# Feed-forward head: first tiles' statistics before the taps' chain, the taps' inputs and copies in other buffers

### Which function is being tuned?

```python
x = x + attn_a(layernorm(x), ...)
x = x + ffn(layernorm(x), ...)
x = x + attn_b(layernorm(x), ...)      # a convolution along the rows, with 16 decaying terms, then silu
x = x + ffn(layernorm(x), ...)         # the same weights again

# ffn: 16 experts, 6 for each row, and a shared one
shared_out = silu_and_mul(xf @ shared_w1.T) @ shared_w2.T
logits = xf @ gate_w.T
routing_weights, selected = top_k(softmax(logits), 6)
gate_up = einsum('th,eoh->teo', xf, w1);  act = silu_and_mul(gate_up)
moe_out = einsum('te,tei,ehi->th', combine, act, w2)

# attn_b: the taps of the convolution
p = sigmoid(delta) * sigmoid(alpha);  q = 1 - p
k[d, l] = sum_n p * beta * gamma * sqrt(1/16) * q ** l
```

### What was edited?

`tap_columns` moves on VectorE from ahead of item -10 into item 2, between that item's weight split and the statistics of tile 4. The matmuls of the copies move on TensorE to the start of item 3, and ScalarE's copies out of PSUM into item 3; the copies use PSUM banks 6 and 7 (those of the outputs) instead of 0 and 1. The taps' raw inputs and the triangle lie in `rows` instead of the third `acc` buffer, and the queue no longer waits for the taps before it loads tile 2.

```diff
+        TAPS_AT = 2
...
-        scratch = acc[:, 2].rearrange("p b e -> p (b e)")
+        scratch = rows[:, 16:20].rearrange("p b e -> p (b e)")
...
             for i in range(2):
                 down_rows(i)
-            sp.wait_ge(s["taps_d"], 1)
-            sp.wait_ge(s["taps_a"], 3)
             load_rows(2)
...
+            def taps_out():
+                for r in range(2):
+                    act.wait_ge(s["taps_p"], r + 1)
+                    act.activation(taps[:, 2 * r:2 * r + 2], psum[:, 6 + r, :].rearrange("p (m e) -> p m e", e=E), ACT.Copy).then_inc(s["taps_a"], 1)
...
             act.activation(ones[:], tri, ACT.Identity, scale=0.0, bias=1.0).then_inc(s["taps_a"], 1)
-            for r in range(2):
-                act.wait_ge(s["taps_p"], r + 1)
-                act.activation(taps[:, 2 * r:2 * r + 2], psum[:, r, :].rearrange("p (m e) -> p m e", e=E), ACT.Copy).then_inc(s["taps_a"], 1)
             act.activation(warm[:, 0:1], warm[:, 0:1], ACT.Silu)
...
+                if n == TAPS_AT + 1:
+                    taps_out()
                 if 0 <= n - 3 < NI and closes(n - 3):
                     output(n - 3)
...
-            tap_columns()
             done = 0
             for n in range(FIRST, END):
...
+                if n == TAPS_AT:
+                    tap_columns()
                 for what, *key in at_dve.get(n, ()):
...
-                        last = pe.matmul(psum[:, r, j * P:(j + 1) * P], ones[:].bitcast(F32), diag[:, lo:lo + P], start=True, stop=True)
+                        last = pe.matmul(psum[:, 6 + r, j * P:(j + 1) * P], ones[:].bitcast(F32), diag[:, lo:lo + P], start=True, stop=True)
...
-                if n == 0:
+                if m == 0:
                     pe.wait_ge(s["wl"], 4)
+                    pe.wait_ge(s["taps_a"], 5)
...
             pe.wait_ge(s["const"], 16)
-            taps_to_all()
-            pe.wait_ge(s["taps_a"], 5)
             for n in range(FIRST, END):
+                if n == TAPS_AT + 1:
+                    taps_to_all()
                 if 0 <= n < NI:
                     gate_up(n)
```

### Where does the old version spend its time?

How to read it: one execution, slowest core, us unless ns; L and a number is a source line. 1 busy time by engine, 2 the same in 40 slices (tenths; PEclk the granted TensorE clock), 3 DMA queues, 4 the chain that set the end, 5 groups by cost and what they waited for, 6 DMA issues and landing times.

```text
span 2140.4 us, 43521 instructions
## 1 busy us (share of the span) xinstructions
PE 1970.3 (92%) x11870; PEld 1385.5 (65%) x11870; DVE 1379.7 (64%) x3810; ACT 1223.1 (57%) x3036; POOL 1111.3 (52%) x1284
## 2 busy tenths in 40 slices
PE   5887999899884999999999999999999599999997
PEld 4434444444433777777777777777777477777775
DVE  4667789687884776444476576655776264666657
ACT  2565576577763565555566565555666355555553
POOL 1434455355672467775320456666566467526535
PEclk9788899799976999999999999999999799999998
DMA  3186796656605655766555565645656466767724
GB/s 115 33 217 139 209 236 140 192 121 109 119 20 137 189 168 175 237 220 192 164 157 160 176 201 179 217 149 166 202 169 215 143 191 219 226 190 237 212 83 131
DMA packets 262463, 361.43 MB, mean 169 GB/s; under 512 B 51552, under 2 KB 226976, under 8 KB 261536
## 3 DMA queue, kind: packets, MB, share of 16 engines
q1 hardware_dynamic: 224608, 256.35, 42.7%
q0 software_dynamic: 36864, 100.71, 14.7%
q10 hardware_dynamic: 768, 1.57, 0.4%
HBM read 209.34 MB, written 180.22 MB: 182 GB/s over the span
## 4 chain that ended last, share of the span: by engine, by line
PE 58%; POOL 3%; DVE 2%; issue 2%; DMA 2%; ACT 1%; SPq 0%; POOLq 0%; DVEq 0%; ACTq 0%
PE ffn_psum L1764 31%; PE ffn_psum L1793 15%; PE ffn_psum L1773 5%; PE ffn_psum L1732 5%; POOL rows L1341 2%; POOL xs L1326 1%; DMA rows<-ys,idx 1%; PE ffn_psum L1745 1%; DMA xin<-xs 0%; PE ffn_psum L1809 0%; DMA xs<-xn,idx 0%; ACT xn L1413 0%; PE ffn_psum L1807 0%; ACT L1394 0%; ACT L1393 0%
## 5 line engine op out<-in xcount | busy, mean ns | idle before, releaser
L1764 PE MATMUL ffn_psum<-w,xt 128*128 (+1 forms) x2152 | 737.0, 465 | 6.8 <-issue 6.3
L1341 POOL DMA_INDIRECT rows<-ys,idx x384 | 374.6, 976 | 323.1 <-DMA ys<-yo 121.8
L1764 PEld LDWEIGHTS ffn_psum<-w,xt 128*128 128x128 f32 x2152 | 367.9, 191 | 135.2 <-issue 20.8
L1366 ACT ACTIVATE sg<-ffn_psum 128x176 f32<-128x176 f32 x602 | 191.0, 317 | 457.0 <-PE ffn_psum L1764 456.9
L1793 PE MATMUL ffn_psum<-wd,ah 128*128 (+1 forms) x1806 | 445.1, 315 | 1.9 <-DVE al L1536 1.7
L1536 DVE TENSOR_TENSOR al<-ffn_psum,ah 128x256 fp32r<-128x256 f32 x602 | 254.4, 423 | 214.7 <-ACT ah L1373 208.1
L470 DVE TENSOR_TENSOR a<-a 128x1024 f32<-128x1024 f32 (+2 forms) x304 | 328.2, 1105 | 91.8 <-ACT a L366 91.4
L366 ACT ACTIVATE a<-attn_psum 128x1024 f32<-128x1024 f32 (+1 forms) x320 | 290.4, 942 | 128.7 <-PE attn_psum L690 128.1
L1326 POOL DMA_INDIRECT xs<-xn,idx x288 | 286.5, 995 | 132.2 <-issue 77.0
L1530 DVE TENSOR_TENSOR ac<-sg,ffn_psum 128x64 f32<-128x64 f32 x602 | 131.4, 218 | 294.1 <-ACT sg L1366 269.2
L1793 PE MATMUL ffn_psum<-wd,al 128*128 (+1 forms) x1204 | 312.8, 281 | 0.0
(11 more groups left out here) (192 smaller groups left out, 2419.6 us busy)
## 6 DMA issues: line engine op xcount, KB each, us to landing
xin<-xs SPq DMA_DIRECT2D x474, 128.0 KB
ys<-yo SPq DMA_DIRECT2D x474, 128.0 KB
acc<-x SPq DMA_DIRECT2D x24, 512.0 KB, 4.3
qt<-by_head SPq DMA_DIRECT2D x42, 256.0 KB, 8.9
kt<-by_head SPq DMA_DIRECT2D x42, 256.0 KB, 8.5
xs<-x SPq DMA_DIRECT2D x3, 2944.0 KB, 20.6
by_head<-sq SPq DMA_DIRECT2D x14, 512.0 KB, 6.0
by_head<-cs SPq DMA_DIRECT2D x14, 512.0 KB, 8.0
```

Source lines behind the costliest of these rows:

```text
L1341: pool.indirect_dma_start(rowset(q, b)[:, k, :], None, ys[g % 3][0:NBK[g] * P, :], bass.IndirectOffsetOnAxis(at, 0)).then_inc(s_rows[j % 4 ...
L1764: last = pe.matmul(GU(n)[:, 0:wide], x[:, k * P:(k + 1) * P], of(k), start=k == 0, stop=k == KE - 1)
```

### How fast was the old version?

| | |
|---|---|
| median of 3 runs | 2140.82 us (2139.65 to 2144.95) |
| the profiled execution | 2142.19 us, span 2140.4 us, mean granted clock 0.948 |
| busy share | PE 92%, DVE 64%, ACT 57%, POOL 52% |
| last matmul of attention begins | 661.35 us |
| first matmul of gate item 0 begins | 687.12 us |
| first matmul of item 8 begins | 697.93 us |
| PE busy in 670 to 680, 680 to 690, 690 to 700 us | 3.75, 3.89, 9.05 us; granted clock 0.50 in each |
| PE busy in 700 to 710 us | 10.00 us; granted clock 0.97 |

### What was predicted before the run?

The feed-forward head was taken as one chain of waits, with TensorE busy nearly always afterwards. Item 3 about 5.6 us later, less a 1.1 us wait falling away, gave net +4.5 us: 2145.3 us, range 2138 to 2151.

### What happened to the run time?

Run time stayed within half a per cent, up by 0.46%.

| | before | changed |
|---|---|---|
| median of 12 runs each, same chip | 2142.92 us (2135.51 to 2149.05) | 2152.33 us (2144.98 to 2159.94) |
| span of the profiled execution | 2140.4 us | 2150.4 us (its own time 2152.24 us) |

The ratio is 1.0046, 95% interval 1.0029 to 1.0063, so 6.2 to 13.5 us slower. (The ratio is estimated from all runs of both kernels; it need not equal the quotient of the medians.) The forecast was 2145.3 us, which is 4.5 us more than the 2140.8 us known then, with a range up to 2151 us.

A forecast was written before the change was run, and what follows sets the result against it.

The forecast's parts named there:

- The cost of the moved work: Ahead of gate item 3: chain 4.33 us on VectorE, then sixteen matmuls 3.75 us on TensorE; item 3 about 5.6 us later.
- a wait for late statistics: Between gate item 3 and the first full item: about 1.1 us of the 6.6 us there would fall away.
- ScalarE's two copies: Taps' copies on ScalarE in the head: 1.2 us, claimed hidden or nearly so.
- The gain of the front: Start of the feed-forward head: VectorE's 3.5 us idle saved at most; second tile's normalisation and first gate item come earlier.
- The slower case of the prediction: Head: weights' rows not landed, front gives only 1 us; longer lower clock costs 2 us more: 2150 us.
- The range: Whole kernel: 2138 to 2151 us around 2145.3 us; slower by over 0.3% given chance 0.28.

### Why was the prediction wrong, and what the loss is?

The main cause of the measured loss of 9.4 us (2142.92 to 2152.33 us, interval of the ratio 1.0029 to 1.0063) is that the taps' chain on VectorE (4.3 us) and the sixteen matmuls that wait for it (3.8 us) were moved from a stretch in which the head was waiting for rows and weights anyway into one in which TensorE's next gate item waits for them. With the chain and the copies put back alone, and the new buffers and banks kept, the kernel took 2142.46 us, where the kernel before had 2141.49 us on that chip (ratio by all runs 0.9999, 0.9979 to 1.0019). The trace shows 7.0 us of the loss in the head. The rest of the difference between the two profiled executions is 2.5 us of attention, which is the same code in both, and 0.5 us from the first full item to the end.

Over the six profiled executions of before, after and the experiments attention ended, by the head's first load, between 662.6 and 667.7 us, so that part is scatter of an execution. Whether the medians' remaining 2.4 us have a cause is not settled; the interval holds 7.0 us. In the twelve runs of the changed kernel the shortest, 2144.98 us, had the highest mean granted clock, 0.947, and the longest, 2159.94 us, the lowest, 0.938; of the kernel before only the profiled execution's clock is known on this chip, 0.948, so the clock's part in the 2.4 us stays open.

Point by point:

- **The cost of the moved work: right.** The prediction had 4.33 us for the chain and 3.75 us for the matmuls, in series ahead of gate item 3. They took 4.34 and 3.78 us, and item 3 began 7.97 us after the chain did. It was right too that 1.1 us comes back before item 8, by the end of a wait for late statistics: +8.12 us at item 3, +7.02 us at item 8. ScalarE's two copies were hidden.
- **The gain of the front: this step failed.** The prediction took the whole of VectorE's idle stretch of 3.5 us ahead of the weights' split (its subtraction of what ScalarE has rounded) as gained, and carried it unchanged to the start of the chain, "Item 3 ... could now begin near 687.9, but VectorE ends item 2's copy and a weight split near 688.8". The size at the front was nearly right. ScalarE, freed of the taps' copies, came to the weights' rounding early and waited 5.55 us for the weights' rows to land, so the second tile's normalisation and gate item 0 came 2.63 us sooner; in three further executions that also had the statistics first, item 0 came 3.0, 3.1 and 3.7 us sooner, so 3.5 lies within what was seen. What failed is the carrying over: the gain did not reach item 2. VectorE does its jobs in a fixed order and has the statistics of tile 3 ahead of the copies of the first logits. It idled 4.17 us for those rows, where it had idled 1.82 us in the kernel before, and the rows were there 22.3 us after the head's first load (22.55 us before). That wait stood in the trace of the kernel before already, and the prediction does not count it. So VectorE was done with item 2's weight split 0.9 us sooner than before, not 3.5, and the net was +7.0 us where the prediction had +4.5.
- **Why the rows come no sooner.** The engine that issues the transfers needs 0.37 to 0.51 us for each, and has 37 of them ahead of tile 3's rows, the head's first load among them: it issues without a break for 18.2 us. In the kernel before, the last of them was out at 683.37 us and the rows' request at 683.98. The wait for the first normalised tile had 0.6 us to give, and no more. Requested ahead of eight weight transfers, in a single run, the same rows were used 2.6 us sooner than in the changed kernel and item 8 began 2.9 us sooner; there the queue stood 1.38 us for the first normalised tile, which is the next limit.
- **The slower case of the prediction** (the weights' rows not landed, so that the front gives only 1 us, and 2 us more at a lower clock) was true in its first half alone, and in part: the weights' rows were late (2.63 us of gain were left, not 1). A longer stay at the lower clock is not what cost: item 8, the first full one, took 2.80 us after and 2.76 us before, on the same level, and all from its start to the end of the span took 0.5 us more.
- **The range.** Its upper end of 2151 us lay 1.3 us under the measured median. Of the distance from 2145.3 to 2152.3 us, 2.5 us are the failed step, 2.1 us are the kernel before, whose median over 12 runs was 2142.9 and not the 2140.8 of the three given, and 2.4 us are the part that no trace explains.

Two further runs say how little was to be had. Without any of the taps' work the kernel took 2137.44 us, ratio to the kernel before 0.9993 (0.9975 to 1.0012), and its item 8 began only 1.2 us sooner than before. With the chain in VectorE's wait for tile 1's rows, and the matmuls on an idle TensorE, it took 2139.87 us, ratio 0.9998 (0.9979 to 1.0017), and item 8 began 1.1 us sooner.

The Trainium skill, page "DMA: Bandwidth & Descriptors", section "Rules for kernel authors", says that spreading transfers over several issuing engines brings no bandwidth, as they share the same 16 DMA engines, and saves only issue time of the sequencer. The queue's unbroken 18.2 us of issuing are such time. No run here issued the weights from another engine; the DMA engines were themselves busy 0.85 of the time from 680 to 690 us in the changed kernel, so what it would bring is open.

### What carries over to other kernels?

Work of which nobody needs the result soon belongs in a wait, not merely later: before moving it, look at who waits for whom at the old place and at the new one, and count in full what will stand in front of the pacing engine there. A gain at the front of a chain is worth only what the next input allows. Follow each engine's order to its next wait for a transfer, and read in the queue's own timeline how much earlier that transfer could be issued: here 0.6 us, against the 3.5 us that were counted on.

### What did the runs show of the hardware that was not expected?

Issuing a transfer costs the queue's engine time that adds up. Four weight transfers of this head took 2.04 us to issue in a row, and the 37 transfers ahead of tile 3's rows 18.2 us. The DMA engines were near full in part of that time as well: their mean busy share in the kernel after was 0.98 from 680 to 685 us and 0.72 from 685 to 690.

The clock rose and fell again before the first full item. With tile 3's rows requested early, TensorE idled 5.19 us up to 692.61 and was then busy with the taps' matmuls and the gate items. The windows of that kernel (length, busy time of PE, PEld, DVE, ACT and POOL with instructions, granted clock, DMA share, GB/s):

```profile
690.00:695.00 5.00, 2.39 (x11) 2.39 (x12) 4.10 (x21) 0.00 (x0) 0.64 (x3) 0.50 0.60 174
695.00:700.00 5.00, 4.29 (x31) 4.01 (x31) 2.02 (x19) 2.26 (x7) 0.87 (x2) 0.84 0.67 162
700.00:705.00 5.00, 5.00 (x18) 3.23 (x18) 1.66 (x6) 1.35 (x5) 0.00 (x0) 0.66 0.10 28
705.00:710.00 5.00, 5.00 (x27) 3.53 (x25) 3.62 (x19) 4.92 (x15) 0.00 (x0) 1.00 0.00 2
```

The same four gate matmuls took 0.52 us there and 0.88 us on the lower level, and item 8 was slow again at 2.76 us. Between the rise and the fall TensorE was busy 2.3 us of the 3 from 697 to 700 us. With the chain and the copies put back the clock rose behind the copies' matmuls too (0.64 from 675 to 680 us and 0.70 from 680 to 685), and so it did with the chain in the wait for tile 1's rows (0.82 from 675 to 680); in both it was back at 0.50 before gate item 0. In none of the other five kernels did a gate item ahead of item 8 run at the higher level. So the clock of the first items is not to be counted on either way: 0.8 us at most here. The Trainium skill, page "TensorE: Matmul & The Clock Gate", Part 1, has the clock at either half or full rate, by how busy TensorE has been of late; the durations here agree with two levels, 1.2 and 2.4 GHz: 0.88 and 0.52 us for the same four matmuls.
